# Nine norms of an audio tower: gamma and beta multiplied into the weights behind them

## The chip, the cores and the metric

One Trainium2 chip with 8 cores. The same program runs on all cores, on 4 sequences; each core works on all of them in the first part and on one of them in the later parts, and writes its part of the output. The metric is the device time in microseconds (us) of the slowest core; lower is better.

A core has five engines with queues of their own, which meet through semaphores: TensorE (PE; its weight loads are listed as PEld), VectorE (DVE), ScalarE (ACT), GpSimd (POOL) and SyncE (SP), which issues the DMAs here.

## The reference

The input is (4, 750, 64). After a token stage of windows follow four levels, each an attention-like part and a feed-forward part with residuals. The two parts that matter here, cut:

```python
# L1_attn: associative memory; ln_g, ln_b, Wo, bo are its output
fused = gate0 * positional(x) + gate1 * content(x)      # cumulative sums
out = layernorm(fused, ln_g, ln_b) @ Wo + bo            # (x - m) / sqrt(v + eps) * g + b

# L3_attn: inner transformer, DEPTH = 4
for i in range(DEPTH):
    h = _layernorm(x, ln1_g[i], ln1_b[i])
    x = x + _linear_attn(h, Wq[i], Wk[i], Wv[i], Wo[i], bo[i])
    h = _layernorm(x, ln2_g[i], ln2_b[i])
    x = x + (gelu(h @ W1[i] + b1[i]) @ W2[i] + b2[i])
```

Gamma and beta differ per feature (64 of them) and are inputs, as the weights are. D = 64; nine such norms are touched: one at the output of the memory, and two in each of four inner layers.

## The kernel before, in words

Tokens lie in tiles of P = 124 rows; a sequence has NT = 6 tiles (744 tokens, 742 of them real). The first part works on pairs of sequences, 12 tiles, and runs twice (b = 0 and 1); the memory (`memory(b)`) belongs to it. Then each core takes its own sequence, 6 tiles: expert heads, an attention, product keys (the longest part, about 860 to 1500 us), the inner transformer (1542 to 1692 us) and a last part.

The program is written out as a chain of blocks. In a block every engine has its own list of instructions, in order; between two blocks stands a barrier of all engines (line 399 in the trace). The order is that of the code; there is no scheduler.

- `keep(pe, us)` issues dummy bf16 matmuls of 248 columns into bank 7, one per 0.107 us asked for (line 414, `nothing_bf,ident_bf`). They keep TensorE at work while it waits.
- `norm(src, dst, ...)` is one block. VectorE takes statistics (L457, L460), subtracts the mean in two halves (L466), and after ScalarE's square root (L510) and a reciprocal (L469) multiplies by it in two halves (L472). With gamma and beta follow two passes over all tiles (L491, L494). TensorE first issues its dummies, then turns tile after tile (L533): without gamma and beta a tile's transpose waits for its half of L472, with them all wait for the end of the last pass (L530: `pe.wait_ge(s["normed"], nt if scaled else t + 1)`). ScalarE (L516) and VectorE (L499) copy the turned banks to SBUF, and `jobs` are the multiplications behind the norm (L601), in the same block.
- The dummies of a norm: `idle = 0.7 + 0.3 * nt`, and 0.1 * nt more for each of gamma and beta.
- `memory(b)`, block of the phases: projections (L601), then ScalarE takes Abs (L1853) and sines (L1856, L1857) of keys and queries while TensorE issues 117 dummies, and VectorE does the cumulative sums and splits the results (L1874 to L1880).
- `inner_layer(l, i)`: first norm with keys (`c`, 2 multiplications of 372 columns) and queries and values (`t`); the attention block (L2441 to L2498), where TensorE's list begins with `keep(pe, 2.1)` and waits for the exponential of the keys; second norm; and `mixture`, the feed-forward block (L1560 on). The layer's weights, 960 columns, lie in `LW[i]` (`layer_weights`), two buffers in turn; the next layer's are loaded by SyncE in the first norm's block. In these 960 columns 0 to 191 are the query, value and key weights, 192 to 255 the output's, 256 to 511 W1, 512 to 703 W2 and b2, and 704 to 959 the four vectors gamma and beta of both norms, each repeated over the rows.

Of the kernel before, what the change touches and what calls it, by code (L numbers as in the profile page):

```python
# [33 lines left out]
ACT = mybir.ActivationFunctionType  # L34
# [32 lines left out]
DEPTH = 4  # L67
# [42 lines left out]


def constants():

# [30 lines left out]
def layout(i):  # L144
# [32 lines left out]
    w["h1_g2"] = aug(i["L1_attn_Wg2"], i["L1_attn_bg2"])  # L177
    w["h1_g"], w["h1_b"] = _rows(i["L1_attn_ln_g"]), _rows(i["L1_attn_ln_b"])
    w["h1_o"] = aug(i["L1_attn_Wo"], i["L1_attn_bo"])
# [85 lines left out]
    for l in range(DEPTH):  # L265
        at = 0
        for a in (i["L3_attn_Wq"][l], i["L3_attn_Wv"][l], i["L3_attn_Wk"][l], aug(i["L3_attn_Wo"][l], i["L3_attn_bo"][l]),
                  aug(i["L3_attn_W1"][l], i["L3_attn_b1"][l]),
                  i["L3_attn_W2"][l].reshape(2, 128, D).transpose(1, 0, 2).reshape(128, -1), aug(np.zeros((D, D), np.float32), i["L3_attn_b2"][l]),
                  _rows(i["L3_attn_ln1_g"][l]), _rows(i["L3_attn_ln1_b"][l]), _rows(i["L3_attn_ln2_g"][l]), _rows(i["L3_attn_ln2_b"][l])):  # L270
            lw[l, :a.shape[0], at:at + a.shape[1]] = a
            at += a.shape[1]
# [45 lines left out]
class Tower:  # L318
# [1504 lines left out]
    def memory(self, b):  # L1823
# [10 lines left out]
        with self.block() as block:  # L1834
# [9 lines left out]
            @block.tensor  # L1844
            def _(pe):
                pe.wait_ge(s["copied_d"], 4)
                self.keep(pe, 12.6)

            @block.scalar
            def _(act):  # L1850

                for u in (k, q):
                    act.activation(u[0:D], u[0:D], ACT.Abs).then_inc(s["step_act"], 1)  # L1853
                act.wait_ge(s["step_act"], 2)
                for u in (k, q):
                    act.activation(u[0:D], u[0:D], ACT.Sin, bias=self.w("half_pi")[0:D, :], scale=-PI_DOWN).then_inc(s["phase_ready"], 1)  # L1856
                    act.activation(u[D:128], u[D:128], ACT.Sin, scale=PI_DOWN).then_inc(s["phase_ready"], 1)  # L1857
# [29 lines left out]
        def combine(dve, link):  # L1887
            g = lambda j: self.GL2[:, :, j:j + 1].broadcast_to((P, self.nt, D))
            for j in range(self.seqs):
                a = self.A[:, NT * j:NT * j + NT]  # L1890
                last = dve.tensor_tensor(a, a, self.w("inv_pos").unsqueeze(2).broadcast_to((P, NT, D)), ALU.mult)
                if j + 1 < self.seqs:
# [6 lines left out]
        self.softmax_block(self.GL2, self.nt, 2, after=combine, idle=6.0)  # L1899
        self.norm(self.Y, self.A, self.nt, D, 1e-5, gamma=self.w("h1_g"), beta=self.w("h1_b"), turned=self.C1,  # L1900
                  jobs=[("t", self.wx("h1_o"), self.C1, self.A, None)])
        with self.block() as block:
# [484 lines left out]
    def product_keys(self):  # L2387
# [24 lines left out]
        for g in range(PKH // 2):  # L2412
            self.key_pair(g)

    def load_layer(self, sp, l, i, sem):

        sp.dma_start(self.LW[i], self.dram["layers"][bass.ds(l, 1)].rearrange("o p c -> (o p) c")).then_inc(sem, 16)

    def inner_layer(self, l, i):
# [6 lines left out]
        xt = self.XT[:, 0:L]  # L2426
        self.norm(self.R, self.X, NT, D, 1e-5, gamma=W[0:P, 704:768], beta=W[0:P, 768:832],
                  loads=(lambda sp: self.load_layer(sp, l + 1, 1 - i, s["loaded"]), 16), turned=self.XT,
                  jobs=[("c", W[:, 128:192], xt, self.KT, None), ("t", W[:, 0:128], xt, self.QV, None)])

# [6 lines left out]
        with self.block() as block:  # L2437
# [25 lines left out]
            @block.scalar  # L2463
            def _(act):
                self.tables(act, ACT.Exp)
                act.wait_ge(s["max_ready"], 1)
                act.activation(KT[:, 0:REAL], KT[:, 0:REAL], ACT.Exp, bias=KM[:, 1:2], scale=scale, accum_out=KM[:, 2:3]).then_inc(s["exp_ready"], 1)
                act.wait_ge(s["centred"], 1)
                act.activation(queries, queries, ACT.Exp, scale=scale).then_inc(s["queries_exp_ready"], 1)
                act.wait_ge(s["queries_turned"], 4)  # L2470
                act.activation(C1[0:D, 0:4 * P], self.bank(3)[0:D, 0:4 * P], ACT.Copy).then_inc(s["queries_copied_act"], 1)

            @block.tensor
            def _(pe):
                self.keep(pe, 2.1)
                pe.wait_ge(s["exp_ready"], 1)
# [20 lines left out]
                for t in range(NT):  # L2497
                    last = pe.matmul(self.bank(5)[0:P, D * t:D * t + D], C1[0:D + 1, P * t:P * t + P], self.CW, start=True, stop=True)  # L2498
                last.then_inc(s["prod_ready"], 1)
        self.norm(self.R, self.X, NT, D, 1e-5, gamma=W[0:P, 832:896], beta=W[0:P, 896:960], turned=self.XT)  # L2500
        self.mixture(self.R, self.XT, None, 128, lambda e, c: ([W[:, 256 + 128 * c:384 + 128 * c]],), None,
                     lambda e, c: W[:, 512 + D * c:576 + D * c], ([W[:, 640:704]], self.XT), 1, False, ((0, HALF), (HALF, HALF)))
# [130 lines left out]
def first_sequences(t):  # L2633
# [13 lines left out]
    t.MW = t.sb("mixture_weight_parts", [128, 2, (E0 + 1) * F0], F32R)  # L2647
    t.MB = t.sb("mixture_bias_parts", [128, 2, D], F32R)
    t.XR = t.sb("input_rows", [ROWED, t.seqs, RUN * D])
    t.mixture_weights = t.HB.rearrange("p a l -> p (a l)")[:, 0:(E0 + 1) * F0]  # L2650
# [50 lines left out]
def own_sequence(t, out):  # L2701
# [86 lines left out]
    with ExitStack() as last:  # L2788
        t.ctx = last
        t.QV = t.sb("inner_queries_values", [P, NT, 2 * D])  # L2790
        t.XS = t.sb("own_token_parts", [128, LO], F32R)
        t.GS = t.sb("own_gate_parts", [128, LO], F32R)
        t.GT2 = t.sb("own_gates_twice", [P, NO, 2 * D])
        t.MW = t.sb("own_mixture_weight_parts", [128, 2, 2 * E3 * F3_WIDE], F32R)
        with t.block() as block:
            @block.tensor
            def _(pe):
                t.keep(pe, 0.9)

            @block.sync  # L2800
# [66 lines left out]
```

## Time and profile before

| what | us |
|---|---|
| time before, median of 3 runs | 1814.9 (1813.24 to 1816.94) |
| the profiled execution's own time | 1814.92 |
| span of its slowest core, core 3 | 1813.4 |
| spans of all cores | 1801.0 to 1813.4 |
| granted TensorE clock, mean of a core | 0.943 to 0.948 |
| busy on core 3: TensorE, its weight loads, VectorE, ScalarE, GpSimd | 1581.7, 1123.4, 1089.9, 757.8, 109.8 |
| of TensorE's busy time, dummies (2455 records) | 312.4 |

Times in a timeline count from the span's start, on core 3. A timeline row has start, duration, engine, line, operation, output<-input, and in brackets how long the engine sat idle before it and what it waited for. An x with a number at its end says how many instructions are merged. [...] One f32 multiplication shows as two records on TensorE.

### The profile page before, as it was taken

The numbers are of one execution on the slowest core, as the hardware profiler recorded it, in microseconds if no ns is written. First come the engines' busy times: TensorE is split into PE (matmuls) and PEld (weight loads), VectorE is DVE, ScalarE is ACT, GpSimd is POOL, SyncE is SP. The second block draws the span as 40 slices with busy tenths as digits, with TensorE's granted clock in tenths as the row PEclk, the third lists the DMA queues.
The fourth block names the chain that finished last, engine by engine and source line by source line (L and its number), as shares of the span: only waits on it lengthen the run. The fifth ranks groups of instructions, "written<-read, shape, count | busy, mean of one in ns | idle before, by whom it ended". The sixth has DMA issues, their size and how long they took to land. (4 is left out here: it accounts for less than half of the span.)

```text
span 1813.4 us, 32392 instructions; the slowest of 8 cores (1801.0 to 1813.4 us)
## 1 busy us (share of the span) xinstructions
PE 1581.7 (87%) x8858; PEld 1123.4 (62%) x8858; DVE 1089.9 (60%) x3541; ACT 757.8 (42%) x1494; POOL 109.8 (6%) x352
## 2 busy tenths in 40 slices
PE   7889998899996899978299989989998998877888
PEld 4666775676676555576166656666665666656755
DVE  6656445645445654254778768857976885544544
ACT  3246513225521344513056546645654663333232
POOL 2100010200011000000201001100100110000200
PEclk9999989999988888889599999999999999999998
DMA  6300000000003100000010030021012003100000
GB/s 164 86 1 2 1 1 1 1 1 1 1 1 105 76 1 1 1 1 1 1 35 1 28 116 3 1 111 35 1 56 90 1 2 116 60 12 12 1 1 3
DMA packets 15445, 51.49 MB, mean 28 GB/s; under 512 B 2696, under 2 KB 7688, under 8 KB 13480
## 3 DMA queue, kind: packets, MB, share of 16 engines
q1 hardware_dynamic: 15272, 49.42, 8.7%
q8 instruction: 80, 1.31, 0.3%
q14 instruction: 93, 0.76, 0.1%
HBM read 43.12 MB, written 0.10 MB: 24 GB/s over the span
## 5 line engine op out<-in xcount | busy, mean ns | idle before, releaser
L2333 PE MATMUL psum<-hidden,tables 128*128 128x372 f32 x1024 | 403.9, 478 | 2.0 <-DVE hidden L2373 2.0
L414 PE MATMUL psum<-nothing_bf,ident_bf 124*124 124x248 bf16 x2455 | 312.4, 287 | 83.9 <-PEq L399 79.4
L414 PEld LDWEIGHTS psum<-nothing_bf,ident_bf 124*124 124x124 bf16 x2455 | 287.1, 146 | 102.9 <-issue 100.4
L2343 ACT ACTIVATE hidden<-psum 128x372 f32<-128x372 f32 x512 | 245.8, 482 | 169.7 <-PE psum L2317 154.1
L2317 PE MATMUL psum<-score_parts,pair_of_keys 128*128 128x372 f32 x512 | 308.7, 607 | 0.0
L2373 DVE SCALAR_TENSOR_TENSOR hidden<-psum,hidden 128x372 f32<-128x372 f32 x512 | 270.1, 539 | 60.5 <-ACT hidden L2343 56.5
L2333 PEld LDWEIGHTS psum<-hidden,tables 128*128 128x128 f32 x1024 | 183.4, 190 | 66.0 <-issue 6.8
L2317 PEld LDWEIGHTS psum<-score_parts,pair_of_keys 128*128 128x128 f32 x512 | 97.0, 190 | 59.8 <-issue 0.6
L408 ACT ACT_TABLE_LOAD x47 | 60.3, 1283 | 111.8 <-PEq L399 111.8
L1744 DVE TENSOR_TENSOR expert_hidden<-expert_hidden,psum 128x372 f32<-128x372 f32 x144 | 71.4, 542 | 50.5 <-ACT expert_hidden L1730 50.4
L1730 ACT ACTIVATE expert_hidden<-psum,weights_sequences 128x372 f32<-128x372 f32 x144 | 72.7, 571 | 44.6 <-PE psum L1674 44.5
L1274 DVE TENSOR_REDUCE block_maxima<-psum 124x4 f32<-124x496 f32 x96 | 53.7, 604 | 32.9 <-PE psum L1175 24.2
L769 DVE TENSOR_REDUCE neg_max_of_part<-psum 124x1 f32<-124x744 f32 (+4 forms) x66 | 42.9, 649 | 49.6 <-PE psum L697 43.6
L1674 PE MATMUL psum<-token_parts,mixture_weight_parts 128*128 128x372 f32 x288 | 70.1, 345 | 2.1 <-PEq L399 2.0
L2112 POOL TENSOR_TENSOR pair_candidates<-best_of_side 124x32 f32<-124x32 f32 (+4 forms) x150 | 27.3, 215 | 603.9 <-DVE best_of_side L2077 603.9
L838 ACT ACTIVATE probs<-psum,neg_max_of_part 124x744 f32<-124x744 f32 (+4 forms) x66 | 43.2, 655 | 47.6 <-DVE neg_max_of_part L770 41.1
L1674 PEld LDWEIGHTS psum<-token_parts,mixture_weight_parts 128*128 128x128 f32 x288 | 48.5, 188 | 21.6 <-issue 21.6
L830 ACT ACTIVATE probs_t_of_part<-psum 124x496 f32<-124x496 f32 (+1 forms) x66 | 32.7, 495 | 62.7 <-PE psum L708 62.0
L1692 PE MATMUL psum<-expert_hidden,weights_sequences 128*64 128x372 f32 x288 | 53.8, 490 | 0.5 <-DVE expert_hidden L1744 0.5
L1172 PE MATMUL psum<-head_keys,head_queries 128*124 128x496 f32 (+3 forms) x128 | 45.2, 409 | 6.7 <-DMA head_queries<-zero_rows 4.5
L693 PE MATMUL psum<-picked_kv,attention_queries 128*124 128x512 f32 (+6 forms) x128 | 46.3, 465 | 4.2 <-PEq L399 4.2
L2083 DVE MATCH_REPLACE8 side_scores<-best_of_side,side_scores 124x64 f32<-124x64 f32 x240 | 47.5, 208 | 0.0
(515 smaller groups left out, 2455.1 us busy)
## 6 DMA issues: line engine op xcount, KB each, us to landing
tables<-in_tables SPq DMA_DIRECT2D x10, 2048.0 KB, 13.5
windows<-in_x SPq DMA_DIRECT2D x12, 504.0 KB
score_parts<-score_parts SPq DMA_DIRECT2D x64, 93.0 KB, 2.2
key_head_weights<-in_head_weights SPq DMA_DIRECT2D x10, 288.0 KB, 13.6
layer_weights<-in_layers SPq DMA_DIRECT2D x5, 480.0 KB, 4.4
tables<-in_pack_late SPq DMA_DIRECT2D x1, 1872.0 KB, 7.1
weights_own<-in_pack_own SPq DMA_DIRECT2D x1, 1692.0 KB, 10.8
expert_hidden<-in_mixture SPq DMA_DIRECT2D x1, 1152.0 KB, 15.5
```

Of the source, the lines that this page charges most:

```text
L408: act.preload_act_table(func)
L414: pe.matmul(self.bank(bank)[0:P, 0:2 * P], self.identb[:, :], self.still[:, :], start=True, stop=True)
L1274: dve.tensor_reduce(BM(n)[:, a, 4 * h:4 * h + size[h]], B[0:P, 0:size[h] * P].rearrange("p (b c) -> p b c", c=P), AX.X, ALU.max).then_inc( ...
L1674: last = pe.matmul(U(n), wt, src[:, cols(h)], start=(k == 0), stop=(k == 1))
L1692: pe.matmul(O(h)[D * c:D * c + D], out_w(e, c), G(n), start=(e == 0 and c == 1), stop=(e == experts - 1), skip_group_check=True).then_inc( ...
L1730: act.activation(G(n), U(n), ACT.Gelu, bias=hidden_bias(e, c)).then_inc(s["hidden_act"], 1)
L1744: dve.tensor_tensor(G(n), G(n), B(n // 2), ALU.mult).then_inc(s["hidden_used"], 1)
L2083: last = dve.match_replace(out=sides[:, g], in_to_replace=v16[:, g, 8 * r:8 * r + 8], in_values=sides[:, g], imm_value=LOWEST)
L2317: pe.matmul(Z(n), self.PICK[:, 128 * (c % 8):128 * (c % 8) + 128], self.SPLIT[:, u, c // 8, 0:width(u)], start=True, stop=True).then_inc(s ...
L2333: pe.matmul(KV(u), self.TABLES[u // 2][:, 128 * c:128 * c + 128], PK(m), start=(c == 0), stop=(c == NC - 1)).then_inc(s["pv_ready"], 1)
L2343: act.activation(E(n), Z(n), ACT.Exp).then_inc(s["exp_ready"], 1)
L2373: dve.scalar_tensor_tensor(PK(n), Z(n), 0.0, E(n), ALU.is_gt, ALU.mult).then_inc(s["picked"], 1)
```

## The change

The weights behind a norm are multiplied with a matrix of gamma and beta, once, on TensorE, and the norm leaves both out. `_scale_and_shift(g, b)` makes a 128x128 matrix on the host, with gamma on its diagonal, beta in column 64 and a 1 in the corner; it stands where the repeated vectors stood, so the packs keep their sizes. The 65th row of the turned tokens is 1, as before, so row 64 of the folded weights is the bias.

For the memory the product is made in the phase block of the first pair and copied to `OF`. For an inner layer `fold` makes both products (192 and 256 columns) in bank 6, and `take_folded` lets ScalarE copy all 448 columns to `FW[i]`. Layer 0's are made in the block ahead of the inner transformer, those of layers 1 to 3 in the attention block of the layer before, after `keep(pe, 0.9)`, which was `keep(pe, 2.1)`. The last layer has the shorter `keep` too, and nothing to fold.

```diff
+def _scale_and_shift(g, b):
+    out = np.zeros((128, 128), np.float32)
+    out[:D, :D] = np.diag(np.asarray(g).reshape(-1))
+    out[:D, D] = np.asarray(b).reshape(-1)
+    out[D, D] = 1.0
     return out
...
-    w["h1_g"], w["h1_b"] = _rows(i["L1_attn_ln_g"]), _rows(i["L1_attn_ln_b"])
+    w["h1_a"] = _scale_and_shift(i["L1_attn_ln_g"], i["L1_attn_ln_b"])
...
             @block.tensor
             def _(pe):
                 pe.wait_ge(s["copied_d"], 4)
+                if b == 0:
+                    pe.wait_ge(s["copied_a"], 4)
+                    pe.matmul(self.bank(6)[:, 0:D], self.wx("h1_a"), self.wx("h1_o"), start=True, stop=True).then_inc(s["out_done"], 1)
                 self.keep(pe, 12.6)
...
+                if b == 0:
+                    act.wait_ge(s["out_done"], 1)
+                    act.activation(self.OF[:, :], self.bank(6)[:, 0:D], ACT.Copy).then_inc(s["out_done"], 1)
                 for u in (k, q):
                     act.activation(u[0:D], u[0:D], ACT.Abs).then_inc(s["step_act"], 1)
...
-        self.norm(self.Y, self.A, self.nt, D, 1e-5, gamma=self.w("h1_g"), beta=self.w("h1_b"), turned=self.C1,
-                  jobs=[("t", self.wx("h1_o"), self.C1, self.A, None)])
+        self.norm(self.Y, self.A, self.nt, D, 1e-5, turned=self.C1, jobs=[("t", self.OF[:, :], self.C1, self.A, None)])
...
+    def fold(self, pe, i):
+
+        W = self.LW[i]
+        pe.matmul(self.bank(6)[:, 0:192], W[:, 704:832], W[:, 0:192], start=True, stop=True)
+        pe.matmul(self.bank(6)[:, 192:448], W[:, 832:960], W[:, 256:512], start=True, stop=True).then_inc(self.s["jobs_ready"], 1)
+
+    def take_folded(self, act, i):
+
+        act.wait_ge(self.s["jobs_ready"], 1)
+        act.activation(self.FW[i], self.bank(6)[:, 0:448], ACT.Copy).then_inc(self.s["jobs_done"], 1)
...
-        self.norm(self.R, self.X, NT, D, 1e-5, gamma=W[0:P, 704:768], beta=W[0:P, 768:832],
+        F = self.FW[i]
+        self.norm(self.R, self.X, NT, D, 1e-5,
...
                 act.activation(C1[0:D, 0:4 * P], self.bank(3)[0:D, 0:4 * P], ACT.Copy).then_inc(s["queries_copied_act"], 1)
+                if l + 1 < DEPTH:
+                    self.take_folded(act, 1 - i)
 
             @block.tensor
             def _(pe):
-                self.keep(pe, 2.1)
+                self.keep(pe, 0.9)
+                if l + 1 < DEPTH:
+                    self.fold(pe, 1 - i)
                 pe.wait_ge(s["exp_ready"], 1)
...
-        self.norm(self.R, self.X, NT, D, 1e-5, gamma=W[0:P, 832:896], beta=W[0:P, 896:960], turned=self.XT)
-        self.mixture(self.R, self.XT, None, 128, lambda e, c: ([W[:, 256 + 128 * c:384 + 128 * c]],), None,
+        self.norm(self.R, self.X, NT, D, 1e-5, turned=self.XT)
+        self.mixture(self.R, self.XT, None, 128, lambda e, c: ([F[:, 192 + 128 * c:320 + 128 * c]],), None,
...
             @block.tensor
             def _(pe):
+                t.fold(pe, 0)
                 t.keep(pe, 0.9)
+
+            @block.scalar
+            def _(act):
+                t.take_folded(act, 0)
```

How it stands on the engines. TensorE from layer 0's first norm to the transposes of the keys in its attention block, before (the 34 and 19 rows of `nothing_bf,ident_bf` are dummies, `xn_of_part` the normalised tiles, `xt_of_part` the turned ones):

```order
L414 MATMUL psum<-nothing_bf,ident_bf 124x248 x34
L527 UNCONDITIONAL_BRANCH
L533 MATMUL psum<-weights_first,xn_of_part 64x124 x6
L587 UNCONDITIONAL_BRANCH
L601 MATMUL psum<-xt_of_part,layer_weights 64x372 x2
L601 MATMUL psum<-layer_weights,xt_of_part 124x128 x6
L399 UNCONDITIONAL_BRANCH
L2473 UNCONDITIONAL_BRANCH
L414 MATMUL psum<-nothing_bf,ident_bf 124x248 x19
L2478 MATMUL psum<-weights_first,kt_of_part 124x64 x6
```

The same place of the changed kernel:

```order
L423 MATMUL psum<-nothing_bf,ident_bf 124x248 x23
L536 UNCONDITIONAL_BRANCH
L542 MATMUL psum<-weights_first,xn_of_part 64x124 x6
L596 UNCONDITIONAL_BRANCH
L610 MATMUL psum<-xt_of_part,folded_weights 64x372 x2
L610 MATMUL psum<-folded_weights,xt_of_part 124x128 x6
L408 UNCONDITIONAL_BRANCH
L2501 UNCONDITIONAL_BRANCH
L423 MATMUL psum<-nothing_bf,ident_bf 124x248 x8
L2432 MATMUL psum<-layer_weights 128x192
L2433 MATMUL psum<-layer_weights 128x256
L2508 MATMUL psum<-weights_first,kt_of_part 124x64 x6
```

Eleven dummies are gone from the norm and eleven from the attention block, where the two multiplications that fold the next layer's weights stand now. In the last layer these two are missing and the 8 dummies stand alone.

ScalarE in the phase block of the first pair, before (`gate_hidden` is the last projection, `kt_of_part` and `qt_of_part` the phases of keys and queries):

```order
L613 ACTIVATE gate_hidden<-psum 16x372 x2
L1849 UNCONDITIONAL_BRANCH
L1853 ACTIVATE kt_of_part<-kt_of_part 64x1488
L1853 ACTIVATE qt_of_part<-qt_of_part 64x1488
L1856 ACTIVATE kt_of_part<-kt_of_part,weights_first 64x1488
```

And in the changed kernel:

```order
L622 ACTIVATE gate_hidden<-psum 16x372 x2
L1861 UNCONDITIONAL_BRANCH
L1866 ACTIVATE folded_out_weights<-psum 128x64
L1868 ACTIVATE kt_of_part<-kt_of_part 64x1488
L1868 ACTIVATE qt_of_part<-qt_of_part 64x1488
L1871 ACTIVATE kt_of_part<-kt_of_part,weights_first 64x1488
```

The copy of the folded output weights stands ahead of both Abs.

## Rows read from the trace of the kernel before

**Rows 1.** The page's head: span of the slowest core, and of all.

```profile
span 1813.4 us, 32392 instructions; the slowest of 8 cores (1801.0 to 1813.4 us)
```

**Rows 2.** Instructions of line L491, gamma: duration min/median/max in ns, first and last start.

```profile
L491 DVE TENSOR_TENSOR xn_of_part<-xn_of_part,layer_weights x8: 557/558/559, 1548.5 to 1678.8; 124x384 f32<-124x384 f32 x8
L491 DVE TENSOR_TENSOR a_of_part<-a_of_part,weights_sequences x2: 959/959/959, 269.7 to 548.1; 124x768 f32<-124x768 f32 x2
```

**Rows 3.** Timeline: six-tile norm with gamma and beta, layer 0, full clock.

```profile
1545.23 3.84 PE L414 MATMUL psum<-nothing_bf,ident_bf 124*124 124x248 bf16 x34 [0.40 <-PEq L399]
...
1547.78 0.62 DVE L472 TENSOR_TENSOR xn_of_part<-xn_of_part,stat_of_part 124x192 f32<-124x192 f32 x2 [0.17 <-DVE stat_of_part L469]
...
1549.87 0.87 PE L533 MATMUL psum<-weights_first,xn_of_part 124*64 124x124 f32 x6 [0.80 <-DVE xn_of_part L494]
...
1551.32 1.44 PE L601 MATMUL psum<-xt_of_part,layer_weights 128*64 128x372 f32 x4 [0.57 <-ACT xt_of_part L516]
```

**Rows 4.** Timeline: six-tile norm without gamma and beta, before product keys.

```profile
825.02 2.62 PE L414 MATMUL psum<-nothing_bf,ident_bf 124*124 124x248 bf16 x23 [0.67 <-PEq L399]
...
827.86 0.63 DVE L472 TENSOR_TENSOR xn_of_part<-xn_of_part,stat_of_part 124x192 f32<-124x192 f32 x2 [0.17 <-DVE stat_of_part L469]
...
828.36 0.87 PE L533 MATMUL psum<-weights_first,xn_of_part 124*64 124x124 f32 x6 [0.73 <-DVE xn_of_part L472]
...
829.81 1.44 PE L601 MATMUL psum<-xt_of_part,weights_own 128*64 128x372 f32 x4 [0.57 <-ACT xt_of_part L516]
```

**Rows 5.** Timeline: twelve-tile norms, the memory's with both, the next without.

```profile
268.59 1.03 DVE L472 TENSOR_TENSOR a_of_part<-a_of_part,stat_of_part 124x384 f32<-124x384 f32 x2 [0.17 <-DVE stat_of_part L469]
...
273.93 2.78 PE L601 MATMUL psum<-weights_sequences,hidden_of_part 128*124 128x64 f32 x24 [0.38 <-DVE hidden_of_part L499]
...
284.26 1.03 DVE L472 TENSOR_TENSOR xn_of_part<-xn_of_part,stat_of_part 124x384 f32<-124x384 f32 x2 [0.17 <-DVE stat_of_part L469]
...
287.01 2.78 PE L601 MATMUL psum<-residual_weights,xt_of_part 128*124 128x64 f32 x24 [0.39 <-DVE xt_of_part L499]
```

**Rows 6.** Timeline: TensorE in norms with low clock, with 34 and 23 dummies.

```profile
578.65 4.64 PE L414 MATMUL psum<-nothing_bf,ident_bf 124*124 124x248 bf16 x23 [7.35 <-PEq L399]
...
1565.22 5.45 PE L414 MATMUL psum<-nothing_bf,ident_bf 124*124 124x248 bf16 x34 [0.98 <-PEq L399]
...
1570.50 0.80 PE L533 MATMUL psum<-weights_first,xn_of_part 124*64 124x124 f32 x6
```

**Rows 7.** Timeline: phase block of the first pair.

```profile
214.08 1.43 ACT L1853 ACTIVATE kt_of_part<-kt_of_part 64x1488 f32<-64x1488 f32 x1
...
214.16 12.60 PE L414 MATMUL psum<-nothing_bf,ident_bf 124*124 124x248 bf16 x117
...
223.07 0.94 DVE L1876 CAST token_parts<-qt_of_part 128x1488 fp32r<-128x1488 f32 x1 [0.77 <-ACT qt_of_part L1857]
```

**Rows 8.** Timeline: layer 0, attention block, barrier behind it, feed-forward block.

```profile
1557.52 0.55 PE L2478 MATMUL psum<-weights_first,kt_of_part 64*124 64x64 f32 x6 [0.22 <-ACT kt_of_part L2467]
...
1561.23 0.58 ACT L2471 ACTIVATE hidden_of_part<-psum 64x496 f32<-64x496 f32 x1 [3.22 <-PE psum L2489]
...
1565.18 1.28 ACT L408 ACT_TABLE_LOAD   x1 [3.37 <-PEq L399]
...
1572.14 1.49 PE L1560 MATMUL psum<-xt_of_part,layer_weights 128*128 128x372 f32 x4 [0.83 <-PEq L399]
```

**Rows 9.** Timeline: the block ahead of the inner transformer.

```profile
1539.68 1.03 PE L414 MATMUL psum<-nothing_bf,ident_bf 124*124 124x248 bf16 x8 [0.92 <-PEq L399]
...
1540.60 0.71 POOL L2810 MEMSET hidden_of_part<- 64x744 f32 x1
```

**Rows 10.** Busy time by window: half layers; the clock stands behind POOL.

```profile
1581.50:1601.50 20.00, 15.68 (x127) 12.81 (x127) 11.10 (x37) 6.53 (x10) 0.00 (x0) 1.00 0.08 25
...
1617.30:1639.30 22.00, 17.41 (x127) 13.47 (x128) 11.22 (x37) 6.55 (x11) 0.00 (x0) 0.92 0.08 24
...
1675.50:1692.70 17.20, 13.85 (x79) 10.19 (x80) 6.17 (x25) 5.63 (x10) 0.00 (x0) 0.90 0.00 1
```

More of the change, by code:

```diff
@@ L108, in _block_diagonal @@
         out[i * r:(i + 1) * r, i * c:(i + 1) * c] = b
+    return out
+def _scale_and_shift(g, b):
[3 more added lines that the diff above has]
+    out[D, D] = 1.0
     return out
@@ L269, in layout @@
                   i["L3_attn_W2"][l].reshape(2, 128, D).transpose(1, 0, 2).reshape(128, -1), aug(np.zeros((D, D), np.float32), i["L3_attn_b2"][l]),
-                  _rows(i["L3_attn_ln1_g"][l]), _rows(i["L3_attn_ln1_b"][l]), _rows(i["L3_attn_ln2_g"][l]), _rows(i["L3_attn_ln2_b"][l])):
+                  _scale_and_shift(i["L3_attn_ln1_g"][l], i["L3_attn_ln1_b"][l]), _scale_and_shift(i["L3_attn_ln2_g"][l], i["L3_attn_ln2_b"][l])):
             lw[l, :a.shape[0], at:at + a.shape[1]] = a
@@ L2426, in inner_layer @@
         xt = self.XT[:, 0:L]
-        self.norm(self.R, self.X, NT, D, 1e-5, gamma=W[0:P, 704:768], beta=W[0:P, 768:832],
+        F = self.FW[i]
+        self.norm(self.R, self.X, NT, D, 1e-5,
                   loads=(lambda sp: self.load_layer(sp, l + 1, 1 - i, s["loaded"]), 16), turned=self.XT,
-                  jobs=[("c", W[:, 128:192], xt, self.KT, None), ("t", W[:, 0:128], xt, self.QV, None)])
+                  jobs=[("c", F[:, 128:192], xt, self.KT, None), ("t", F[:, 0:128], xt, self.QV, None)])
         KM, KT, C1 = self.KM, self.KT[0:D, 0:L], self.C1
@@ L2648, in first_sequences @@
     t.MB = t.sb("mixture_bias_parts", [128, 2, D], F32R)
+    t.OF = t.sb("folded_out_weights", [128, D])
     t.XR = t.sb("input_rows", [ROWED, t.seqs, RUN * D])
@@ L2790, in own_sequence @@
         t.QV = t.sb("inner_queries_values", [P, NT, 2 * D])
+        t.FW = [t.sb(f"folded_weights_{i}", [128, 448]) for i in range(2)]
         t.XS = t.sb("own_token_parts", [128, LO], F32R)
```

## The prediction, made before the changed kernel ran

> **What bounds the kernel now.** I read the page's head first, for the slowest core's span, and then the timeline around every norm that the change touches, because this program is a chain of blocks with a barrier behind each: whatever an engine finishes last in a block delays all that follows, so shares of busy time over the whole span say little here. The slowest core spans 1813.4 us [rows 1]; the profiled execution took 1814.92 us, 1.5 us more, and the median of the runs before is 1814.9 us, so a saving in the trace carries over one to one.
>
> The two VectorE passes that apply gamma and beta are ten pairs: eight on 384 elements at 0.56 us each, in the four inner layers, and two on 768 elements at 0.96 us each, at the output of the associative memory, which runs once per pair of sequences [rows 2]. In the timeline of one inner norm the reader is to see a single file: VectorE's normalising pass (L472), gamma, beta, and only then TensorE's six transposes, which had been idle 0.80 us until beta was done; behind them the copies of the turned tiles, and then the multiplications [rows 3]. TensorE's 34 dummy matmuls there end at 1549.07, 0.8 us before the transposes. So the passes lie on the path that sets the end.
>
> **What the removal is worth.** Two effects add up: the passes go, and the transposes no longer wait for all tiles but start behind the first half of the normalising pass. The trace holds the shape that results, since other norms have no gamma and beta. Counted from the start of L472:
>
> - Six tiles: the multiplications behind the norm start after 1551.32 - 1547.78 = 3.54 us with gamma and beta [rows 3], and after 829.81 - 827.86 = 1.95 us without [rows 4]. The difference is 1.59 us. In the second norm of a layer the same copies end the block, so I take the same difference there.
> - Twelve tiles: 5.34 us with (273.93 - 268.59), 2.75 us without (287.01 - 284.26) [rows 5]. The difference is 2.59 us, twice: 5.2 us.
>
> The dummies shrink with the norm, from 34 to 23 for six tiles. 23 of them took 2.62 us at full clock [rows 4], and the transposes are wanted about 3.0 us after the norm's start, so they don't delay them.
>
> At the low clock it is otherwise. On this core the granted clock falls to half shortly after the start of two of the eight inner norms, at 1565.2 [rows 6] and at 1675.5, where it is 0.90 over the half layer [rows 10]. In the first, the 34 dummies took 5.45 us and the transposes started 5.28 us in, directly behind them [rows 6]: there TensorE, not beta, was last. 23 dummies took 4.64 us where the clock was low from their start [rows 6]. Here about 0.7 us pass before it falls, so some 6 run at full and 17 at half speed, 0.65 + 17 x 0.2 = 4.1 us, and the transposes start 1.1 us earlier than before, instead of 1.6. The second such norm I take alike. Six norms x 1.59 + two x 1.1 = 11.7 us.
>
> **What is added.**
>
> - The folding in the phase block, once (b == 0). ScalarE's queue gets, ahead of the two Abs, a wait for one f32 multiplication of 64 columns and a copy. TensorE was free for it at 214.16, where its dummies started; ScalarE began the Abs at 214.08 [rows 7]. A multiplication as short as this is all latency; I take 0.3 us for it, 0.2 us for the hop to ScalarE (as transposes start behind the first half of L472, 827.86 + 0.63/2 = 828.17 to 828.36 [rows 4]), and 0.25 us for the copy of 64 columns, between an eighth of the 0.58 us that ScalarE takes for 496 columns [rows 8] and that whole time. From 214.16 that ends at 214.9, 0.8 us behind the old start; the ends are 0.5 and 1.1. Everything queued behind it moves: four sines in a row, and VectorE's copy L1876 waits 0.77 us for the last of them [rows 7]. So the full 0.8 us go to the end of that block. In the second pair nothing is added.
> - The folding of the next layer in the attention block of layers 0 to 2. TensorE drops 11 of 19 dummies (11 x 0.11 = 1.2 us) and gets 192 + 256 f32 columns; two multiplications of 372 columns took 1.49 us [rows 8], so these cost 448/744 of that, 0.9 us. It waits for ScalarE's exponential anyway (0.22 us idle until it) [rows 8], and now waits 0.3 us more. The copy of 448 columns (about 0.55 us, by the 0.58 us of L2471's 496) stands behind L2471, at 1561.8; the block ends late, ScalarE idles 3.37 us until the barrier [rows 8]. Cost 0. Without that cover it would be 0.55 us a layer.
> - Layer 0's folding, in the block that waits for GpSimd's memsets to 1541.31. TensorE starts there at 1539.68 [rows 9]: 0.9 us of folding and 8 dummies of 1.0 us end near 1541.6, so TensorE may be last by 0.2 us. The copy ends near 1541.3. I take 0.2 us, from 0 to 0.5.
>
> **Sum.** 1814.9 - 5.2 - 11.7 + 0.8 + 0.2 = 1799.0; I forecast **1799 us**, 0.9% less. All eight cores do the same work, so the slowest keeps about its place among 1801.0 to 1813.4.
>
> **The rivals.** [...] The cores do the same work and differ by 12 us [rows 1], and in the trace half a layer at full clock throughout takes 20.00 us, and the same half with a low stretch 22.00 us (granted clock 0.92) [rows 10]: 2.0 us for one. Every saving before such a point shifts all that follows against those stretches.
>
> 1. *More low stretches.* Before the fall at 1565.9 TensorE had short multiplications, then 0.98 us of idleness, then few dummies. The change removes 11 dummies from each inner norm and 11 from each attention block, where layers 0 to 2 get 0.9 us of folding for 1.2 us of dummies, but the last layer gets nothing: there TensorE will idle about 1.4 us ahead of the exponential instead of 0.22. Against it: the gap ahead of the transposes shrinks from 0.80 to some 0.4 us. Two to five more stretches give 1803 to 1809, say **1805 us**. [...]
> 2. *Fewer.* A shift can as well take low stretches off the path, and the transposes no longer stand behind a full set of dummies. Two or three fewer give 1793 to 1795, say **1794 us**.
> 3. *Slower than before.* The clock falls in every half layer and in some blocks around. With 15.9 us to spare and 3.6 us (0.2%) beyond it, this needs (15.9 + 3.6)/2.0, some ten stretches more on the slowest core than now; eight half layers, two of them low already, can't give that alone. With twelve: **1823 us**.
> 4. *The change doesn't shorten the path.* The transposes would have to keep their start, held by dummies or by a wait put elsewhere. The 23-dummy norm speaks against it [rows 4]. About **1814 us**.
>
> **How the numbers follow.** The forecast (1796 to 1802) 0.60, more stretches 0.20, fewer 0.12, slower 0.03, no effect 0.05. The range of 8 in 10 takes in the forecast, nearly all of rival 1 and most of rival 2's span from 1793 on: 1793 to 1808. A measurement can tell about 0.2%, 3.6 us, from no change: faster than that 0.91, within 0.05, slower 0.04.
>
> **What would show it.** In the profile after: no L491 and L494 on layer_weights; transposes 3.0 us after the start of a six-tile norm, 0.5 us behind the start of the normalising pass; multiplications behind the twelve-tile norm 2.75 us after that pass starts; the two Abs 0.8 us later behind a 128x64 copy, in the first pair alone; TensorE idle before the exponential, most in the last layer; first halves of a layer of 18.4 us where the clock stays full (20.0 before). The forecast is wrong if transposes start behind dummies at full clock, if the copy to the folded weights delays a barrier, or if the granted clock in the inner layers falls in more than two half layers beyond the present ones.

## The result, and the profile after

| | us |
|---|---|
| before, median of 20 runs | 1817.2 (1813.2 to 1840.9) |
| changed, median of 20 runs | 1809.1 (1806.3 to 1871.7) |
| ratio | 0.9951, 95% interval 0.9936 to 0.9965 |
| profiled execution of the changed kernel | 1809.03, span 1807.5 on core 7 |
| spans of all cores | 1798.2 to 1807.5 |
| granted TensorE clock, mean of a core | 0.936 to 0.943 |

The medians are over all runs, some of them disturbed; every ratio here leaves those out. The change is worth 8.9 us (6.4 to 11.6) where the prediction had 15.9, and 1809.1 lies 1.1 us above its range. Part of that miss is the base: over 20 runs the kernel before takes 1817.2, not the 1814.9 on which the sum was built.

First the head of the page; against [rows 1], VectorE's instructions fell from 3541 to 3521, the twenty passes.

```profile
span 1807.5 us, 32047 instructions; the slowest of 8 cores (1798.2 to 1807.5 us)
PE 1579.9 (87%) x8700; PEld 1118.8 (62%) x8700; DVE 1077.5 (60%) x3521; ACT 759.8 (42%) x1499; POOL 109.8 (6%) x352
```

The timeline of layer 0's first norm, core 7 of the changed kernel, which answers [rows 3]:

```profile
1548.99 2.62 PE L423 MATMUL psum<-nothing_bf,ident_bf 124*124 124x248 bf16 x23 [1.74 <-PEq L408]
...
1551.54 0.63 DVE L481 TENSOR_TENSOR xn_of_part<-xn_of_part,stat_of_part 124x192 f32<-124x192 f32 x2 [0.17 <-DVE stat_of_part L478]
...
1552.05 0.87 PE L542 MATMUL psum<-weights_first,xn_of_part 124*64 124x124 f32 x6 [0.44 <-DVE xn_of_part L481]
...
1553.49 1.44 PE L610 MATMUL psum<-xt_of_part,folded_weights 128*64 128x372 f32 x4 [0.57 <-ACT xt_of_part L525]
```

TensorE's 23 dummies fill 2.62 us of its wait ahead of the transposes and leave 0.44 us idle. On core 3 before, one dummy starts 0.106 us behind the other where the granted clock is 1.00, and 0.207 us behind it where the clock is 0.50, called half clock from here on; the clock records of all 14 profiles of this document hold no other value. The transposes start 3.06 us after the norm and 0.51 us behind the start of L481; the multiplications 1.95 us behind it, 3.54 before. From this norm to the next (1548.99 to 1567.39) it is 18.40 us.

The memory's norm, which answers [rows 5]:

```profile
269.83 1.03 DVE L481 TENSOR_TENSOR a_of_part<-a_of_part,stat_of_part 124x384 f32<-124x384 f32 x2 [0.17 <-DVE stat_of_part L478]
...
272.58 2.78 PE L610 MATMUL psum<-folded_out_weights,hidden_of_part 128*124 128x64 f32 x24 [0.39 <-DVE hidden_of_part L508]
```

2.75 us, 5.34 before. The phase block, which answers [rows 7], core 7:

```profile
214.94 0.43 PE L1858 MATMUL psum<-weights_sequences 128*128 128x64 f32 x2
...
215.48 0.23 ACT L1866 ACTIVATE folded_out_weights<-psum 128x64 f32<-128x64 f32 x1 [0.52 <-PE psum L1858]
...
215.60 1.43 ACT L1868 ACTIVATE kt_of_part<-kt_of_part 64x1488 f32<-64x1488 f32 x1
...
224.58 0.94 DVE L1891 CAST token_parts<-qt_of_part 128x1488 fp32r<-128x1488 f32 x1 [1.51 <-ACT qt_of_part L1872]
```

VectorE's copy L1891 waits 1.51 us for the sine, 0.77 before: 0.74 us later. And layer 0's folding, which answers [rows 9]:

```profile
1543.34 0.56 PE L2432 MATMUL psum<-layer_weights 128*128 128x192 f32 x2 [0.93 <-PEq L408]
1543.74 0.59 PE L2433 MATMUL psum<-layer_weights 128*128 128x256 f32 x2
1544.17 1.01 PE L423 MATMUL psum<-nothing_bf,ident_bf 124*124 124x248 bf16 x8
1545.48 1.77 PE L423 MATMUL psum<-nothing_bf,ident_bf 124*124 124x248 bf16 x15 [0.30 <-PEq L408]
```

The next block's work starts 2.14 us behind this block's, 0.1 more than before. In the places shown the steps of the sum stand as they were costed. To see what went otherwise, I cut both traces at the barriers and took the mean over the 8 cores (us, changed minus before):

| stage | forecast | measured |
|---|---|---|
| the memory's two norms | -5.2 | -5.2 |
| inner layers without the last attention block | -11.7 for all | -11.9 |
| last attention block | in the line above | +0.5 |
| phase block, fold block | +0.8, +0.2 | +0.7, +0.1 |
| causal product of the second pair (untouched) | 0 | +1.6 |
| expert heads (untouched) | 0 | +2.0 |
| product keys, two blocks of the attention (untouched) | 0 | +4.8 |
| last part (untouched) | 0 | +2.0 |
| all else | 0 | -1.2 |
| sum | -15.9 | -6.6 |

The touched places give -15.7 together where -15.9 was forecast (how that sum comes about is taken up below). A net 9.2 us are lost where the diff has no line, over half of them in two blocks. There the windows (busy time by engine, then the granted clock, the DMA share and GB/s) show the same work at another clock. Core 3 before:

```profile
1188.60:1225.40 36.80, 31.45 (x236) 22.79 (x236) 19.20 (x60) 14.42 (x38) 0.00 (x0) 1.00 0.36 137
1225.40:1345.60 120.20, 116.62 (x434) 78.38 (x434) 100.16 (x382) 71.81 (x154) 9.33 (x54) 1.00 0.06 14
```

Core 7 after, and inside the first block and the head of the second:

```profile
1186.00:1226.40 40.40, 36.19 (x236) 26.53 (x236) 19.16 (x60) 14.42 (x38) 0.00 (x0) 0.86 0.32 125
1226.40:1349.20 122.80, 119.15 (x436) 79.60 (x434) 100.46 (x382) 71.80 (x154) 9.33 (x54) 0.98 0.06 14
```

```profile
1205.00:1214.00 9.00, 5.64 (x46) 4.02 (x46) 5.63 (x20) 3.63 (x9) 0.00 (x0) 1.00 0.16 59
1214.00:1228.40 14.40, 14.09 (x66) 10.14 (x67) 3.86 (x11) 2.10 (x5) 0.00 (x0) 0.53 0.00 1
```

TensorE's busy time grows by 7.3 us over the two, VectorE's and ScalarE's don't. From 1214.7 the clock is at half for 13.7 us. What comes just before, on core 7 of the changed kernel:

```profile
1212.19 0.15 DVE L779 TENSOR_SCALAR neg_max_of_part<-neg_max_of_part 124x1 f32<-124x1 f32 x1
...
1212.71 0.28 DVE L786 COPY out_turned<-psum 64x124 f32<-64x124 f32 x1 [0.37 <-issue]
...
1213.19 0.56 DVE L798 TENSOR_TENSOR sq<-psum,row_sum_of_part 124x384 f32<-124x384 f32 x1
...
1213.90 0.40 PE L746 MATMUL psum<-weights_first,out_turned 128*124 128x64 f32 x2 [1.71 <-DVE sq L798]
```

And the same four instructions on core 3 before:

```profile
1214.91 0.15 DVE L770 TENSOR_SCALAR neg_max_of_part<-neg_max_of_part 124x1 f32<-124x1 f32 x1
1215.09 0.28 DVE L777 COPY out_turned<-psum 64x124 f32<-64x124 f32 x1
...
1215.57 0.56 DVE L789 TENSOR_TENSOR sq<-psum,row_sum_of_part 124x384 f32<-124x384 f32 x1
...
1216.27 0.40 PE L737 MATMUL psum<-weights_first,out_turned 128*124 128x64 f32 x2 [1.36 <-DVE sq L789]
```

In the changed kernel VectorE stands still for 0.37 us with nothing to wait for that the profile shows ("issue"), in the middle of a chain that TensorE waits for. TensorE is idle 1.71 us instead of 1.36, and 0.8 us after it goes on, its clock is halved. Before, VectorE has no such gap there: 0.66 us from the start of the TENSOR_SCALAR to that of L789, against 1.00 from L779 to L798. All 8 cores of the changed kernel show this gap and none of before; on 6 of the 8 the clock then falls. Over the whole kernel a core spends 216 us at half clock on the mean, against 197 before.

### The profile page after: what moved, and what is told of

Its sections match the earlier page's. It is cut to its first block and busy times, and to the rows that moved or that the text cites. A ratio compares the mean times of both kernels' runs of the same rounds, so it can differ in the third digit from the quotient of the medians.

```text
span 1807.5 us, 32047 instructions; the slowest of 8 cores (1798.2 to 1807.5 us)
## 1 busy us (share of the span) xinstructions
PE 1579.9 (87%) x8700; PEld 1118.8 (62%) x8700; DVE 1077.5 (60%) x3521; ACT 759.8 (42%) x1499; POOL 109.8 (6%) x352
## 5 line engine op out<-in xcount | busy, mean ns | idle before, releaser
L423 PE MATMUL psum<-nothing_bf,ident_bf 124*124 124x248 bf16 x2279 | 298.5, 291 | 81.9 <-PEq L408 77.4
L423 PEld LDWEIGHTS psum<-nothing_bf,ident_bf 124*124 124x124 bf16 x2279 | 272.7, 149 | 99.9 <-issue 97.4
## 6 DMA issues: line engine op xcount, KB each, us to landing
key_head_weights<-in_head_weights SPq DMA_DIRECT2D x10, 288.0 KB, 13.7
expert_hidden<-in_mixture SPq DMA_DIRECT2D x1, 1152.0 KB, 13.8
```

Source lines behind the costliest of these rows:

```text
L423: pe.matmul(self.bank(bank)[0:P, 0:2 * P], self.identb[:, :], self.still[:, :], start=True, stop=True)
```

## Experiments

**Theory A, the instruction list.** VectorE's records have gaps of 0.25 to 0.45 us marked "issue", 3 on each core before and 4 in the changed kernel, every one at position 59 to 62 of 128 in its list, and the DMA records show instructions arriving in pieces of 8 KB and 16 KB; both are counted below. The theory takes such a gap for the crossing from one piece to the next. The change makes VectorE's list 4 instructions shorter in each of the memory's norms (two passes, two waits), so behind both of them all these places fall 8 instructions later in the program, and one of them now lies in a chain that TensorE waits for. The expectations speak of TensorE's loading too; no run shows it, and the records of its multiplications have 5 gaps of this kind on the 112 cores of the 14 profiles, where VectorE's have 352. **Theory B:** the clock falls by the shift in time, or by chance. **Theory C:** it falls for want of the dummies that the change took out of the inner layers (the prediction's first rival).

### The two halves of the change alone

`inner_only` keeps the memory as before:

```diff
+        self.norm(self.Y, self.A, self.nt, D, 1e-5, gamma=self.w("h1_g"), beta=self.w("h1_b"), turned=self.C1,
+                  jobs=[("t", self.wx("h1_o"), self.C1, self.A, None)])
```

> Only the inner layers' eight norms are folded; the memory's norm and its phase block are as before. Up to the inner transformer every engine has the same list of instructions as before. Theory A (the code ahead of the product keys became shorter in the full change, VectorE's and TensorE's instruction loading stalls at other places, and TensorE's clock falls there): the product keys and the expert heads stay as before, the inner stage gives its 10 to 11 us, ratio about 0.994 to 0.995, as fast as or faster than the full change (0.9951), and the low-clock time of a core stays near 197 us before the inner stage's own changes. Theory B (the low stretches fall by chance, with the time at which a block begins): no reason for the product keys to differ from the kernel before either, same number. Theory C (the fewer dummies of the inner layers cost the clock): inner stage saves less than 10 us per core.

`memory_only` keeps the inner layers, and their `keep(pe, 2.1)`, as before:

```diff
+        self.norm(self.R, self.X, NT, D, 1e-5, gamma=W[0:P, 832:896], beta=W[0:P, 896:960], turned=self.XT)
```

> Only the memory's norm is folded. Theory A: saves 2.6 + 2.6 us in the two norm blocks, pays 0.7 us in the phase block, and pays 5 to 8 us in stages that it does not touch (expert heads, product keys), because the code is 8 VectorE and about 83 TensorE instructions shorter ahead of them: slower than before, ratio 1.000 to 1.002, with low-clock stretches in the pair block of the product keys that was free of them. Theory B: a gain of 4.4 us on the mean of the cores, give or take 2, ratio 0.996 to 0.999, product keys without a systematic low stretch.

Measured: the inner half alone 0.9949 (0.9917 to 0.9981), as much as the whole change; the memory's half alone 1.0003 (0.9978 to 1.0028). By stage the inner half saves 12.0 us in the inner layers and loses nothing in the product keys (0 of 8 cores with the long stretch); the memory's half saves its 5.1 us in the two norms and gives back 6.4 in the product keys (8 of 8 cores), 1.7 in the causal product and 1.2 in the heads. Theory C can't explain this loss: the memory's half removes no dummy of the inner layers and shows it, and the inner half removes them all and doesn't.

### The list put back to its length

`full_dve` adds to the whole change, in each of the memory's norms on VectorE, two one-column memsets, each with its wait: 4 instructions.

```diff
+                    if filler:
+                        for _ in range(2):
+                            link(dve.memset(self.ST2[:, 0:1], 0.0))
```

> As full_both, but only VectorE's list is filled up. If VectorE's loading alone decides (its late copy in the attention block of the product keys), it gives 0.991 to 0.993 as full_both; if TensorE's list matters, it stays at 0.995; if each has a share, about 0.993.

`full_both` lengthens TensorE's list too, by 8-column dummies in the phase block and around the norm (20 in the first pair, 22 in the second):

```diff
+    def filler(self, pe, n):
+        for _ in range(n):
+            pe.matmul(self.bank(7)[0:P, 0:8], self.identb[:, :], self.still[:, 0:8], start=True, stop=True)
```

> The full change, with fillers that bring VectorE's and TensorE's lists back to their old lengths behind the memory: two tiny memsets with their waits on VectorE in the memory's norm (both pairs), and 20 and 22 dummies of 8 columns on TensorE where it idles. Theory A: the stages between memory and inner transformer are as before again, the mean of the cores falls by 4.4 + 10 = 14 us against before, ratio 0.991 to 0.993. Theory B: as the full change, 0.995, or anything within 2 us of it.

Measured: 0.9934 (0.9908 to 0.9961) and 0.9932 (0.9907 to 0.9957). In both the product keys are back at their time of before (-0.1 and 0.0 us, no core with a stretch), and the causal product takes 0.6 and 0.3 us less than before instead of 1.6 more. VectorE's list alone does it; TensorE's added dummies change nothing in these stages, and the two phase blocks take as long as in the change (0.7 and 0.0 us more than before).

### The stall without the change

The sharpest test leaves the change out. To the kernel before, 60 (62, 64) memsets are added on VectorE in each of two projection blocks of the memory in which it is idle:

```diff
+            @block.vector
+            def _(dve):
+                for i in range(60):
+                    dve.memset(self.ST2[:, i:i + 1], 0.0)
```

VectorE's gaps stand at positions 59 to 62 of 128 (352 of 352, counted below). So 120 more puts these places where 8 fewer puts them, and 128 more where they were.

> The kernel before with 60 one-element memsets more on VectorE in each of two projection blocks of the memory part where VectorE is idle, 120 instructions in all: nothing of the change. By the theory of the instruction list (the change made VectorE's list ahead of the product keys 8 shorter, and 120 longer puts its loads of 128 instructions at the same places as 8 shorter) the stretch of low clock in the two product-keys blocks comes as in the change, and these two take some 5 us more than before: ratio to before 1.002 to 1.003. By the theory of a shift in time, or of chance, nothing changes there: ratio 1.000, no stretch of low clock in the product keys. By the theory that the clock is lost only in the inner layers: 1.000 too.

> The kernel before with 62 memsets more in each of the two projection blocks, 124 in all: half way between the run with 120 and that with 128, as if VectorE's list were 4 instructions shorter. By the theory of the instruction list the load that stalls the product keys falls 4 instructions from its place in before: their two blocks are longer by 5 to 6 us if 4 are enough to bring the stall into the chain, and as before if not; in between is not expected, since the clock either falls or doesn't. By the rival of a shift in time: as before.

> As the run with 120, but 64 memsets in each block, 128 in all, so that every load of 128 instructions behind falls at the same place as in the kernel before. By the theory of the instruction list: as before, ratio 1.000, and no stretch of low clock in the product keys. By the theory of a shift in time or of VectorE's added work: the same as with 120, whichever that is.

Windows of the two product-keys blocks, the slowest core of each; with 120:

```profile
1188.20:1227.90 39.70, 35.41 (x236) 26.03 (x236) 19.24 (x60) 14.41 (x38) 0.00 (x0) 0.87 0.32 127
1227.90:1350.00 122.10, 118.45 (x436) 79.15 (x434) 100.09 (x382) 71.81 (x154) 9.36 (x54) 0.99 0.06 14
```

with 124:

```profile
1185.20:1222.00 36.80, 31.54 (x237) 22.92 (x238) 18.88 (x60) 14.42 (x38) 0.00 (x0) 1.00 0.43 137
1222.00:1342.20 120.20, 116.57 (x434) 78.18 (x434) 100.41 (x382) 71.81 (x154) 9.33 (x54) 1.00 0.06 14
```

with 128:

```profile
1188.40:1226.80 38.40, 33.17 (x237) 23.93 (x238) 18.91 (x60) 14.42 (x38) 0.00 (x0) 0.96 0.40 131
1226.80:1347.10 120.30, 116.48 (x434) 78.20 (x434) 100.49 (x382) 71.77 (x154) 9.33 (x54) 1.00 0.06 14
```

And the chain ahead of the fall, with 120, on core 1:

```profile
1214.46 0.15 DVE L770 TENSOR_SCALAR neg_max_of_part<-neg_max_of_part 124x1 f32<-124x1 f32 x1
...
1214.99 0.28 DVE L777 COPY out_turned<-psum 64x124 f32<-64x124 f32 x1 [0.37 <-issue]
...
1216.17 0.40 PE L737 MATMUL psum<-weights_first,out_turned 128*124 128x64 f32 x2 [1.71 <-DVE sq L789]
```

Without one line of the change, the same instruction shows the same 0.37 us of "issue", TensorE the same 1.71 us, on all 8 cores, and the clock falls on all 8: +6.2 us in the two blocks. With 124 and 128 the gap isn't there, and the long stretch on none of 16 cores (+0.1 and +0.4; cores 2 and 3 with 128 have another, 3.4 us long, 6 us ahead of this place). So the position within 128 instructions decides, and the four instructions between 120 and 124 are enough. Theory B falls: the memsets change nothing in time ahead (VectorE was idle), and 8 more of them take the effect away again. The times agree, though by themselves they would not settle it: 1.0025 (0.9998 to 1.0052) with 120, 1.0008 (0.9988 to 1.0028) with 128, one run of 1814.6 with 124 beside a median of 1815.7.

The period can be read from the traces. Counted along VectorE's records, waits included, the copy with the gap is number 4157 in the changed kernel and 4285 with 120 memsets, 128 apart. In all 14 profiles and on all cores VectorE shows 352 such gaps ("issue", 0.25 to 0.45 us), and every one stands at position 59 to 62 of 128.

The load itself shows in the DMA records. Instructions arrive on two queues; the view of core 7 from 1210 to 1214 has one piece on each, that of 8 KB at 1213.2, half a microsecond behind the start of the late copy:

```profile
q8 instruction: 1, 0.02, 1.8%
q14 instruction: 1, 0.01, 0.6%
```

On all 112 cores together, an 8 KB piece on queue 14 starts 0.3 to 1.0 us behind VectorE's position 59 in 5149 of 5960 cases, and behind position 123, half a period away, in 75 of 5848. So VectorE's gaps and the loading of the next 8 KB go together. What exactly VectorE waits for in the gap is not shown: the piece that is seen starts behind it.

Over the same 112 cores queue 14 brings 11108 pieces of 8 KB and queue 8 brings 8888 of 16 KB. VectorE's list passes position 59 of 128 5960 times, and 352 gaps are seen, so at most of these places none shows. The one ahead of TensorE's wait costs 5 to 6 us by way of the clock.

### The last layer's dummies

`last_keep` is the change with the old cover of TensorE's wait where nothing is folded:

```diff
-                self.keep(pe, 0.9)
+                self.keep(pe, 0.9 if l + 1 < DEPTH else 2.1)
```

> The whole change, but the 2.1 us of dummy multiplications ahead of the attention block of the last inner layer are kept there and cut to 0.9 us in the others only. By the theory that the clock falls in the last layer for want of dummies: that layer's attention block, which took 0.85 us more than before, comes back by 0.8 to 1.6 us, ratio 0.9945 against 0.9951 for the change, on the mean of the cores. By the rival that the clock there falls by the instruction list or by chance: the block stays within 0.3 us. The product keys stay 5 us longer than before in both.

The changed kernel, core 7, last attention block: TensorE's wait ahead of the transposes of the keys, and the block's window:

```profile
1660.25 0.54 PE L2508 MATMUL psum<-weights_first,kt_of_part 64*124 64x64 f32 x6 [1.38 <-ACT kt_of_part L2493]
```

```profile
1657.50:1668.50 11.00, 8.28 (x60) 6.75 (x60) 5.63 (x15) 3.39 (x5) 0.00 (x0) 0.84 0.00 0
```

and `last_keep`, core 5:

```profile
1658.01 0.54 PE L2508 MATMUL psum<-weights_first,kt_of_part 64*124 64x64 f32 x6 [0.22 <-ACT kt_of_part L2493]
```

```profile
1655.50:1665.50 10.00, 8.06 (x71) 6.73 (x71) 5.81 (x14) 3.39 (x5) 0.00 (x0) 1.00 0.00 0
```

With 0.9 us of dummies TensorE idles 1.38 us there, and the clock falls in this block on 38 of the 48 cores of six profiles; with 2.1 on none of 24 (three profiles). That much of theory C is shown. On the mean of the cores the block takes as long as before in `last_keep` (0.0), against +0.5 in the first profile of the change and +0.9 in the second, so the dummies are worth 0.5 to 0.9 us, at the lower edge of the 0.8 to 1.6 asked for. With untouched inner layers (`memory_only`, with 120) it is 0.0 too. The whole kernel took 0.9968 (0.9943 to 0.9993), no better than the change; the product keys lost 6.3 us on 8 of 8 cores here too.

### The versions side by side, and a better one

`best1` adds to the change the two memsets of `full_dve`, the last layer's 2.1 us, and two edits in the phase block: the copy goes behind the sines, and 117 dummies of 248 columns become 137 and 139 narrower ones with nearly the same columns in all.

```diff
                 self.keep(pe, 0.9 if l + 1 < DEPTH else 2.1)
...
-                self.keep(pe, 12.6)
+                n = 117 + (20 if b == 0 else 22)
+                for _ in range(n):
+                    pe.matmul(self.bank(7)[0:P, 0:248 * 117 // n], self.identb[:, :], self.still[:, 0:248 * 117 // n], start=True, stop=True)
...
+                if b == 0:
+                    act.wait_ge(s["out_done"], 1)
+                    act.activation(self.OF[:, :], self.bank(6)[:, 0:D], ACT.Copy).then_inc(s["out_done"], 1)
```

> The whole change with four additions: the two memsets on VectorE in each memory norm that put its list back to the length of before, the 2.1 us of dummies kept in the last layer, ScalarE's copy of the folded output weights moved behind the sines of the phase block, and 20 and 22 more, narrower dummies in the two phase blocks with the columns of before. By the theory of the instruction list the product keys stay as before and the fold's 0.7 us in the phase block goes too: mean of the cores 15 to 17 us below before, ratio 0.991 to 0.992. By the rival of chance: between the change and the run with the memsets alone, 0.993 to 0.995.

Its first ratio was 0.9925 (0.9897 to 0.9953). Then the change, `full_dve` and `best1` on one chip:

> The changed kernel as it is, beside the next two on one chip. All theories: 0.995 of before again. By the theory of the instruction list the product keys show their stretch of low clock on most cores again, two blocks together 5 to 6 us longer than before; by that of chance they may not.

> The change with the two memsets on VectorE in each memory norm, once more, beside the change itself on the same chip. By the theory of the instruction list: no stretch of low clock in the product keys, and 3 to 5 us below the run of the change (ratio 0.992 to 0.994). By the rival of chance: the two runs within 1 us of each other.

> The version with the four additions, once more. From its profile, whose cores ended 18.6 us earlier than those of before on the mean, 0.990 to 0.992; from its first ratio, 0.9925. If only the memsets count, as the run beside it, 0.992 to 0.994.

| kernel | median us | ratio to before | cores' mean, us to before | product keys | long stretch there |
|---|---|---|---|---|---|
| change again | 1806.9 | 0.9947 (0.9927 to 0.9967) | -7.6 | +5.6 | 7 of 8 |
| with two memsets | 1802.6 | 0.9922 (0.9894 to 0.9949) | -13.8 | -0.1 | 0 of 8 |
| with all four | 1798.8 | 0.9899 (0.9863 to 0.9936) | -19.3 | +0.2 | 0 of 8 |
| before with 120 memsets | 1819.6 | 1.0025 (0.9998 to 1.0052) | +4.9 | +6.2 | 8 of 8 |
| memory's half | 1820.2 | 1.0003 (0.9978 to 1.0028) | +3.3 | +6.4 | 8 of 8 |
| inner half | 1808.3 | 0.9949 (0.9917 to 0.9981) | -11.9 | 0.0 | 0 of 8 |

The memsets give 4.4 us back by the medians, though the two intervals overlap; in the traces the 5 us of the product keys are there in every kernel whose crossings stand as in the change (37 of 40 cores of five profiles) and in none of the others. The version with four additions is the fastest, 1.0% below before. Its phase block on core 1, second run:

```profile
223.84 0.94 DVE L1896 CAST token_parts<-qt_of_part 128x1488 fp32r<-128x1488 f32 x1 [0.77 <-ACT qt_of_part L1874]
```

```profile
228.39 2.78 PE L613 MATMUL psum<-weights_first,probs_t_of_part 128*124 128x64 f32 x24 [0.57 <-PEq L408]
```

Of its further gain only two parts are clear: with the copy behind the sines, L1896 again waits 0.77 us and the following multiplications start 21.27 us into the stage as before (22.01 in the change), 0.7 us; and the last attention block has no low stretch, 0.6 us. The rest of its 5.5 us over `full_dve` is spread over stages where the clock fell less, and isn't attributed.

## Why the prediction missed

**The terms of the sum.** Most were right: twelve-tile norm 2.59 and 2.56 us against 2.59; phase block 0.74 against 0.8 (the multiplication and the hop took 0.54 us, the copy 0.23; the multiplication's record is 0.43 us for 64 columns, where 192 took 0.56 and 256 took 0.59, so most of it doesn't grow with the columns); fold block 0.10 against 0.2. The folding of the next layer delayed no barrier, as forecast: its copy stands ahead of a long wait. The inner layers as a whole gave 11.4 us against 11.7, but by two errors that nearly cancel, and that is luck.

The four first norms gave 1.9, 1.2, 2.9 and 1.5 us. Of the 2.9 in layer 2, 1.3 are no gain of the missing passes. In the kernel before, VectorE pauses there as well, and on 5 of 8 cores the clock then falls for 3.4 us. Core 3 before, VectorE in that norm, and then the block's window:

```profile
1618.75 0.38 DVE L460 BATCH_NORM_AGGREGATE mean_variance_of_part<-tile_statistics_of_part 124x2 f32<-124x6 f32 x4 [0.16 <-issue]
```

```profile
1617.30:1629.10 11.80, 9.34 (x56) 6.72 (x56) 5.40 (x23) 3.14 (x5) 0.00 (x0) 0.86 0.15 44
```

The pause stands at position 59 of 128. With 120 or 124 memsets, and in `memory_only`, this block is 1.3 us shorter though its norm is untouched; with 128 it is as before. So moving the crossings gives as well as takes. The prediction's price of a low stretch, 22.00 us against 20.00 [rows 10], comes from this very half layer, so about 0.3 of its 2.0 us are the pause.

The four second norms gave 1.0, 1.1, 1.1 and 1.1 us, 4.2 together, where two at 1.59 and two at 1.1 make 5.4. The clock was low in them on 22 of 32 core and norm pairs (23 in the second profile), against 16 before. The 1.1 us lost there and the 0.5 us of the last attention block are rival 1 as it came: about 1.6 us.

**The step that failed** is the first one, "a saving in the trace carries over one to one", together with the first rival's place. The sum had no term for stages that the diff doesn't touch, and these took a net 9.2 us: product keys 4.8, expert heads 2.0, last part 2.0, causal product 1.6, all else -1.2. The rival said "two to five more stretches" and 1803 to 1809, and its number is close (1809.1), but it looked for them where dummies had been removed, "most in the last layer", and priced each at the 2.0 us of a short one. There it cost only the 1.6 us above. A second miss of the same step: the sign "against" a low stretch was looked for only in TensorE's own list, while the idleness that brought it came from VectorE's.

**The base.** 1814.9 was the median of 3; 1817.2 is that of 20. From there the forecast gain would have given 1801.3, so of the 10 us of miss 7 to 8 are mechanism and 2 to 3 base.

**The other rivals.** Fewer low stretches did not happen in the change, but can be had: in `best1` a core spends 187 and 185 us at half clock on the mean of its two profiles. Slower and no effect are excluded by the interval.

**What stays open.** Expert heads moved between -0.5 and +2.4 us over all kernels in no order that I can name. The causal product is 1.3 to 1.7 us longer in the four profiles with VectorE's list 4 shorter there, and -0.8 to +0.4 in the others. But with 124 memsets the list stands at the same position there as 4 shorter does, and this block took only 0.4 us more, with 6.8 us or more at half clock on 4 of 8 cores instead of all 8. So the list alone doesn't explain it, and its chain wasn't read. The last part was 0.4 to 2.5 us longer in every kernel, with 128 memsets least; which crossing is at work there wasn't tried.

Why the changed kernel loses the clock in second norms rather than in first ones isn't shown either: on core 7 of the changed kernel the first norms of all four layers ran at a granted clock of 1.00, and in the second norms of layers 1 to 3 it was at half for 3.4 us each, from 1600.4, 1634.5 and 1668.7.

## What to carry to other kernels

In a program of barriers, a saving in one place is not safe until the trace shows the untouched stages unchanged: compare every stage, not the edited ones, and do it core by core with the granted clock. Here a pause of 0.37 us on VectorE, ahead of work that TensorE waited for, cost 5 to 6 us through TensorE's clock; and a saving can hold such a gift as easily as a loss. So after an edit that alters the number of instructions on an engine, try the same kernel with a few idle instructions on it before judging the edit. And keep dummies where a wait remains: the last pass of a loop, in which the useful filler is missing, needs the old count (here 0.5 to 0.9 us, with half clock on 38 of 48 cores against none of 24).

## Not expected of the hardware

- VectorE shows gaps of 0.37 us marked "issue", whose place in the list repeats with 128 instructions (352 of 352 gaps of 0.25 to 0.45 us at positions 59 to 62): with 120 added, as with 8 removed, the gap stood at the same instruction, the copy of 64x124 in the product keys, on all 40 cores of five profiles, and on none of the 72 cores of the nine other profiles.
- The 0.35 us by which TensorE then waited longer (1.71 us instead of 1.36) came ahead of 13.7 us at half clock on 37 of the 40 cores of five profiles, and on none of 72 in nine others. On the 3 cores left the gap was there as well and the clock stayed, so it raises the chance and doesn't decide alone.
